# Attention weighed for two heads at once by column tiles of TensorE, with smaller pieces of maxima and of weight splits

### What does this kernel compute?

```python
def attention(q, k, v, k_length):          # q = layernorm(x), k = v = ctx_2048
    s = SCALE * jnp.log(k_length.astype(jnp.float32))[:, None, None, None]
    attn = jnp.einsum('bhdq,bhdk->bhqk', qh, kh)          # 32 heads, d = 64, 512 x 512
    attn = jax.nn.softmax(s * attn, axis=-1)
    return jnp.einsum('bhqk,bhdk->bhdq', attn, vh)

x = x + attention(_layernorm(x), ctx, ctx, itok)
xt = _layernorm(x).reshape(2048, 512)
h, u = xt @ w1[e], xt @ w3[e]
y = (silu(h) * u) @ w2[e]                  # routed by sigmoid(xt @ gate_w.T), top 2, and shared
x = x + routed + shared
```

### What does the change do?

Values are weighed for both heads of a pair at once: each head's product has 64 stationary columns and writes its own half of the rows of one `ps_o`. The sums become products of their own with 32 columns of ones, in four column tiles of `ps_d` (two heads, two halves of the chunks), which a small product with `half_sum` adds after VectorE has turned them. Sums and numerators of a pair are taken once, a pair later. Maxima go one bank at a time. All fp32r products of a step now stand ahead of the weighing. The statistics of a pair are taken a step earlier, those of the second layernorm a pair later, so that three tiles instead of two are turned by TensorE at the end. The shared expert's weights are split in 11 pieces over as many steps. `probs` is doubled, in memory that `xt` and `x_rows` use later.

```diff
+def weight_pieces(weights):
+    rows = weights["last_rows"]
+    last = weights["f"][2].shape[1] - 1
+    return [(part, c, P) for part in range(2) for c in range(weights["f"][part].shape[1])] + \
+           [(2, m, rows if m == last else P) for m in range(last + 1)]
...
-    v_t = [sb(f"v_t{p}", [P, KC, 3, DH]) for p in range(2)]
-    probs = [sb(f"probs{p}", [P, KC, L]) for p in range(2)]
+    v_t = [sb(f"v_t{p}", [P, KC, 2, DH]) for p in range(2)]
+    probs = [[xt[:, :, (NT - KC) * P:NT * P], keep["x_rows"][:, :, :]],
+             [sb(f"probs{p}", [P, KC, L])[:, :, :] for p in range(2)]]
...
 # GpSimd, pair
             if within(i, 0, 3):
-                if not isinstance(i, int) or i >= 2:
-                    pool.wait_ge(rstd2_made, i - 1)
                 queries(i + 1, 1, calls)
+            if not isinstance(i, int) or i >= 2:
+                tile_sigma(i - 2, calls)
+            if within(i, 0, 4):
+                queries(i + 2, 0, calls)
             if not isinstance(i, int) or 1 <= i < NT - 1:
                 add_attention(i - 1)
-            if within(i, 0, 4):
-                queries(i + 2, 0, calls)
-            if not isinstance(i, int) or i >= 1:
-                tile_sigma(i - 1, calls)
...
 # ScalarE
-        def numerators(i, p):
-            act.wait_ge(pv_done, 2 * i + p + 1)
+        def numerators(i):
+            act.wait_ge(pv_done, i + 1)
             if not isinstance(i, int) or i >= 1:
                 act.wait_ge(attn_made, i)
-            rows = head_rows[p]
-            nc.scalar.activation(numer[rows, :], ps_o[p][rows, :], ACT.Copy).then_inc(numer_made, 1)
+            nc.scalar.activation(numer[:, :], ps_o[:, :], ACT.Copy).then_inc(numer_made, 1)
...
 # VectorE
-        def take_max(i, p, half):
-            dve.wait_ge(max_ready, 2 * (2 * i + p) + half + 1)
-            nc.vector.tensor_reduce(qmax[p][:, 2 * half:2 * half + 2], ps_max[:, :, :], AX.X, ALU.max).then_inc(max_taken, 1)
+        def take_max(i, p, c):
+            dve.wait_ge(max_ready, 4 * (2 * i + p) + c + 1)
+            nc.vector.tensor_reduce(qmax[p][:, c:c + 1], ps_max[:, c % 2, :], AX.X, ALU.max).then_inc(max_taken, 1)
-        def turn_sums(i, p):
-            nc.vector.transpose(sums_t[head_rows[p], :], ps_o[p][head_rows[1 - p], :]).then_inc(sums_turned, 1)
+        def turn_sums(i):
+            nc.vector.transpose(sums_t[:, :], ps_d[:, :]).then_inc(sums_turned, 1)
+        def invert(i):
+            dve.wait_ge(sums_added, i + 1)
+            nc.vector.reciprocal(recip_col[:, :], ps_d[:, 0:L // 32]).then_inc(recip_made, 1)
...
 # TensorE
+        def max_scores(i, p, c):
+            if c == 0:
+                pe.wait_ge(klo_made, 2 * i + p + 1)
+                pe.wait_ge(qhi_made, 2 * i + p + 1)
+            if c >= 2 or p or not isinstance(i, int) or i >= 1:
+                pe.wait_ge(max_taken, 4 * (2 * i + p) + c - 1)
+            if c == 1 and (p or not isinstance(i, int) or i >= 1):
+                pe.wait_ge(row_made, 2 * i + p)
+            nc.tensor.matmul(ps_max[:, c % 2, :], q_hi[p][:, bass.ts(c, P)], k_hl[p][:, :], start=True,
+                             stop=True).then_inc(max_ready, 1)
...
-                last = nc.tensor.matmul(ps_o[p][:, :], v_t[b][:, c, p:p + 2, :], probs[p][:, c, :], start=c == 0,
-                                        stop=c == KC - 1)
+            for p in range(2):
+                nc.tensor.matmul(ps_o[head_rows[p], :], v_t[b][:, c, p, :], probs[b][p][:, c, :], start=c == 0,
+                                 stop=c == KC - 1)
+        def add_halves(i):
+            pe.wait_ge(sums_turned, i + 1)
+            nc.tensor.matmul(ps_d[:, 0:L // 32], half_sum[:, :], sums_t[:, 0:L:32], start=True,
+                             stop=True).then_inc(sums_added, 1)
+        def sum_up(i, b, half):
+            if half == 0:
+                if not isinstance(i, int) or i >= 1:
+                    pe.wait_ge(recip_made, 2 * i - 1)
+                else:
+                    pe.wait_ge(gate_made, 1)
+            for p in range(2):
+                for j in range(2):
+                    at = (2 * p + j) * 32
+                    last = nc.tensor.matmul(ps_d[at:at + 32, :], ones_f[:, 0:32], probs[b][p][:, 2 * half + j, :],
+                                            start=half == 0, stop=half == 1)
+            if half:
+                last.then_inc(pv_done, 1)
-        def step(i, p, b, turns):
+        def step(i, p, b):
             following = (i, 1) if p == 0 else (i + 1, 0)
+            weighed = (i, b) if p else (i - 1, 1 - b)
+            some = p or not isinstance(i, int) or i >= 1
+            if within(i, p, 2):
+                max_scores(i + 1, p, 0)
             if within(i, p, 1):
                 scores_high(*following)
             if within(i, p, 2):
-                max_scores(i + 1, p, 0)
+                max_scores(i + 1, p, 1)
             if within(i, p, 1):
                 scores_low(*following)
-            weigh_values(i, p, b, [0])
             if within(i, p, 2):
-                max_scores(i + 1, p, 1)
-            weigh_values(i, p, b, [1, 2, 3])
+                max_scores(i + 1, p, 2)
+                max_scores(i + 1, p, 3)
+            if p and within(i, p, -3):
+                add_halves(i - 1)
+            if some:
+                weigh_values(*weighed, 2 * (1 - p))
+                weigh_values(*weighed, 2 * (1 - p) + 1)
+                sum_up(*weighed, 1 - p)
             if within(i, p, 2):
                 spread_row(i + 1, p)
```

More of the change, by code:

```diff
@@ L148, in attention_block @@
     ps_s = ctx.enter_context(nc.psum_tensor("ps_s", [P, KC, L], F32))
-    ps_o = [ctx.enter_context(nc.psum_tensor(f"ps_o{p}", [P, L], F32)) for p in range(2)]
+    ps_o = ctx.enter_context(nc.psum_tensor("ps_o", [P, L], F32))
+    ps_d = ctx.enter_context(nc.psum_tensor("ps_d", [P, L], F32))
     len_landed = sem("len_landed")
@@ L271, in _ @@
             load_part(sp, weights, n, w, w_landed[n])
-        for i in range(4, 6):
-            load(i, i % 2)
-            store(i - 4, i % 2, i % 2)
+        load(4, 0)
+        load(5, 1)
+        store(0, 0, 0)
         with sp.Fori(1, (NT - 4) // 2) as k:
@@ L278, in _ @@
                 load(k * 2 + (4 + b), b)
-                store(k * 2 + b, b, b)
-        for t in range(NT - 4, NT - 2):
+                store(k * 2 + (b - 1), 1 - b, 1 - b)
+        for t in range(NT - 5, NT - 3):
             store(t, t % 2, t % 2)
-        for t, b in ((NT - 2, 2), (NT - 1, 0)):
+        for t, b in ((NT - 3, 2), (NT - 2, 1), (NT - 1, 0)):
             sp.wait_ge(xhat_made, t + 1)
@@ L391, in _ @@
         with pool.Fori(2, NT - 2) as i:
-            pair(i, i * 2 + 3)
-        calls = (NT - 2) * 2 + 3
+            pair(i, i * 2 + 2)
+        calls = (NT - 2) * 2 + 2
         pair(NT - 2, calls)
         pair(NT - 1, calls + 1)
-        tile_sigma(NT - 1, calls + 2)
+        for t in range(2):
+            tile_sigma(NT - 2 + t, calls + 2 + t)
     @block.scalar
@@ L416, in max_row, with exponents @@
             act.wait_ge(row_ready, 2 * i + p + 1)
[L417 to L421, removed]
+            nc.scalar.activation(q_lo[p][DH:DH + 1, :], ps_max[0:1, 1, :], ACT.Copy).then_inc(row_made, 1)
+        def exponents(i, p, b):
+            if not isinstance(i, int) or i >= 2:
+                act.wait_ge(pv_done, i - 1)
             for half in range(2):
@@ L440, in tile_norm @@
             if not isinstance(t, int) or t >= 1 and b < 2:
-                before = min(t, NT - 2) if isinstance(t, int) else t
+                before = min(t, NT - 3) if isinstance(t, int) else t
                 act.wait_ge(xhat_stored, 16 * before)
@@ L451, in step @@
         def step(i, p, b):
-            if within(i, p, -1):
-                numerators(*((i - 1, 1) if p == 0 else (i, 0)))
+            if p and within(i, p, -3):
+                numerators(i - 1)
             if within(i, p, 1):
-                exponents(*((i, 1) if p == 0 else (i + 1, 0)))
+                exponents(*((i, 1, b) if p == 0 else (i + 1, 0, 1 - b)))
             if within(i, p, 3):
@@ L460, in step, with piece_high @@
                 max_row(i + 1, p)
[L461 to L466, removed]
+            if p == 0 and within(i, p, -6):
+                tile_norm(i - 3, 1 - b)
+            if p and within(i, p, -9):
+                tile_copy(i - 4)
+        def piece_high(n):
+            part, c, r = pieces[n]
             act.wait_ge(w_landed[part], part_sum(part))
-            split_high(nc, weights, part, 0, whi_made)
+            nc.scalar.activation(weights["hi"][0][part][0:r, c, :], weights["f"][part][0:r, c, :],
+                                 ACT.Copy).then_inc(whi_made, 1)
         act.wait_ge(consts_made, 1)
@@ L479, in _ @@
         act.wait_ge(scale_made, 1)
-        exponents(0, 0)
+        exponents(0, 0, 0)
         highs(1, 0)
         max_row(0, 1)
[L483 to L490, removed]
+        for i in range(8):
+            for p in range(2):
```

(139 more changed lines are left out.)

76 lines of the change are left out of this document (36 added, 40 removed).

### What did one profiled run look like?

The page is one execution under the profiler, slowest core; times in us unless marked ns, Lnnn a source line. Parts: engine busy times, 40 slices in busy tenths (PEclk is TensorE's granted clock), DMA queues, the critical chain, the costliest instruction groups (busy, mean ns, idle before and its releaser), DMA issues.

```text
span 672.2 us, 13227 instructions
## 1 busy us (share of the span) xinstructions
PE 637.6 (95%) x3676; PEld 527.2 (78%) x3676; DVE 547.8 (81%) x895; ACT 397.5 (59%) x589; POOL 290.4 (43%) x394
## 2 busy tenths in 40 slices
PE   2799989999999998999999999999999999999997
PEld 1566556666666656999989999999999999999996
DVE  5467988788888885696799899899899899895897
ACT  4568878878778864323555655655665665663320
POOL 5457877777777732003224324424434433312000
PEclk9799999999999997999999999999999999999999
DMA  6467344443444410034699999999999999963892
GB/s 204 140 203 229 114 125 126 133 134 115 134 133 124 126 62 32 1 129 143 203 278 288 310 293 280 303 299 281 307 273 300 305 290 298 288 226 107 301 374 95
DMA packets 88541, 136.28 MB, mean 203 GB/s; under 512 B 10840, under 2 KB 48728, under 8 KB 88512
## 3 DMA queue, kind: packets, MB, share of 16 engines
q1 hardware_dynamic: 81152, 111.79, 54.1%
q0 software_dynamic: 7360, 24.12, 10.9%
HBM read 99.70 MB, written 20.97 MB: 180 GB/s over the span
## 4 chain that ended last, share of the span: by engine, by line
PE 60%; DVE 3%; issue 1%; ACT 1%; POOL 0%; DVEq 0%; ACTq 0%; POOLq 0%
PE ps_h L1561 13%; PE ps_h L1562 12%; PE ps_h L1563 12%; PE ps_y L1581 6%; PE ps_y L1582 6%; PE ps_y L1583 6%; PE ps_o L713 1%; PE ps_r L1606 1%; PE ps_r L1639 1%; DVE g_f L1241 0%; PE ps_s L689 0%; DVE g_lo L1250 0%; PE ps_max L669 0%; DVE xt L50 0%; PE ps_s L697 0%
## 5 line engine op out<-in xcount | busy, mean ns | idle before, releaser
L1561 PE MATMUL ps_h<-x_hi,w_hi 128*128 128x256 f32 x744 | 210.7, 283 | 0.4 <-DVE g_f L1241 0.4
L1562 PE MATMUL ps_h<-x_lo,w_hi 128*128 128x256 f32 x744 | 210.1, 282 | 0.0
L1563 PE MATMUL ps_h<-x_hi,w_lo 128*128 128x256 f32 x744 | 209.2, 281 | 0.0
L1561 PEld LDWEIGHTS ps_h<-x_hi,w_hi 128*128 128x128 f32 x744 | 134.3, 181 | 4.6 <-issue 3.1
L1562 PEld LDWEIGHTS ps_h<-x_lo,w_hi 128*128 128x128 f32 x744 | 134.1, 180 | 1.3
L1563 PEld LDWEIGHTS ps_h<-x_hi,w_lo 128*128 128x128 f32 x744 | 134.9, 181 | 0.0
L713 PE MATMUL ps_o<-probs,v_t 128*128 128x512 f32 x256 | 119.8, 592 | 0.0
L548 DVE TENSOR_REDUCE qmax<-ps_max 128x2 fp32r<-128x1024 f32 x64 | 78.3, 1224 | 39.5 <-PE ps_max L669 38.1
L1041 POOL DMA_INDIRECT ys<-y_sb,slots_out x46 | 51.8, 1126 | 102.1 <-ACT y_sb L1152 92.6
L86 DVE TENSOR_TENSOR w_lo<-w_f,w_hi 128x1408 fp32r<-128x1408 f32 x50 | 79.5, 1630 | 1.3 <-ACT w_hi L75 1.3
L713 PEld LDWEIGHTS ps_o<-probs,v_t 128*128 128x128 f32 x256 | 48.5, 189 | 36.1 <-issue 31.9
(11 more groups left out here) (162 smaller groups left out, 1105.1 us busy)
## 6 DMA issues: line engine op xcount, KB each, us to landing
w_f<-in_L_ffn_w_dram SPq DMA_DIRECT2D x46, 704.0 KB, 4.5
w_f<-in_L_ffn_w_dram SPq DMA_DIRECT2D x23, 512.0 KB
xt<-x_rows SPq DMA_DIRECT2D x176, 64.0 KB
xd<-in_x_dram SPq DMA_DIRECT2D x64, 128.0 KB, 2.6
kd<-in_ctx_dram SPq DMA_DIRECT2D x64, 128.0 KB, 2.6
w_f<-in_L_ffn_w_dram SPq DMA_DIRECT2D x23, 192.0 KB
k_rows<-in_ctx_dram SPq DMA_DIRECT2D x64, 64.0 KB, 2.0
x<-in_x_dram SPq DMA_DIRECT2D x2, 2048.0 KB, 10.1
```

Of the source, the lines that this page charges most:

```text
L1561: nc.tensor.matmul(acc, hi[:, c, cols], x_hi[b][:, c, :], start=c == 0, stop=False)
L1562: nc.tensor.matmul(acc, hi[:, c, cols], x_lo[b][:, c, :], start=False, stop=False)
L1563: last = nc.tensor.matmul(acc, lo[:, c, cols], x_hi[b][:, c, :], start=False, stop=c == KC - 1)
```

### What were the times without the change?

| what | us |
|---|---|
| median of 3 runs | 673.34 |
| the profiled execution's own time | 674.02 |
| its span | 672.2 |
| TensorE busy | 637.6 (95%) |
| VectorE busy | 547.8 (81%) |
| ScalarE busy | 397.5 (59%) |
| GpSimd busy | 290.4 (43%) |

### Did it help?

The kernel now needs 0.92% more time.

The kernel after takes 679.9 us (median of 4 runs, 679.12 to 681.57), against 673.46 us of the kernel before on the same chip. The ratio is 1.0092 (95% interval 1.0068 to 1.0116): 6 us slower, where 658 us and a gain were forecast.

A forecast was written before the change was run, and what follows sets the result against it. The prediction took TensorE to pace the heads, with GpSimd's floor limiting the gain: 1.0 us less per pair, 16 us over 16 pairs, less 1 to 2 us at the hand-over, so 673.3 - 15 = 658 us, range 647 to 674.

The forecast's parts named there:

- TensorE sets the pace, it is busy 47 of 50 us.: In the heads, TensorE is the pacing engine, busy 47.1 of 50 us, ahead of ScalarE's 41.5, VectorE's 40.9 and GpSimd's 37.9.
- Column tiles save 1.6 us of TensorE per pair.: In the weighing, numerators fall from 7.0 to about 3.5 us per pair, new sums cost 1.8; TensorE saves about 1.6.
- GpSimd's floor is 13.2 to 13.5 us, so 1.0 us per pair is gained.: In the heads, GpSimd's work plus gaps limits the gain: a pair settles near 13.4 us, 1.0 us less.
- The maxima, which now open the step, may wait for GpSimd's low part of k; 1.2 us per head would give 686 us.: Rival in the heads: shorter weighing no longer covers the chain to the maxima; about 686 us; slower had chance 0.14.
- The hand-over gives 1 to 2 us back, the experts are untouched.: After the heads, a third tile to turn and adding halves cost 1 to 2 us despite shorter last weighing; experts unchanged.

### Why was the prediction wrong?

The main cause: the heads were never paced by the amount of TensorE's work, but by a loop of about 14.2 us per pair of heads through GpSimd, and the change put TensorE's four high products onto that loop. One part of the loop is 8.1 us of GpSimd's own serial work, from its low part of k of a pair's odd head to the scales and the low part of k of the next even head. The other runs from there over maxima, low products, exponents and ScalarE's high part of k to GpSimd's low part of the odd head. In the old order the high products ran before this chain reached TensorE; in the new order they stand behind the wait for it. With the old order of TensorE's step put back and all else of the change kept, the kernel took 674.7 us, 1.0015 of the time before, against 1.0092 with the change whole. With the new order alone in the kernel before, it took 685.6 us, 1.0204, and a pair rose from 14.2 to 15.1 us.

So the order is shown to cost about 5 of the 6 us. How it does so is shown in the kernel before, where a pair grew by the length of the four products at an undisturbed clock. In the kernel after it is more mixed: with the old order put back a steady pair fell only from 14.7 or 14.8 to 14.5 us, and 4 us of the 5.9 by which its last pair begins earlier come from two pairs in which TensorE, with the new order, ran at the lower clock behind a wait. That the kernel with the old order comes out at the time before is also a balance: its steady pairs are about 0.3 us longer than before, and the smaller pieces of weight splitting seem to give about 3 us back, by the traces alone.

**"TensorE sets the pace, it is busy 47 of 50 us."** This step failed. With half of the weighing left out of the kernel before, 3.5 us less of TensorE's work per pair, the undisturbed pairs still took 14.2 us, and the kernel became slower (684.1 us). A busy share of 94% says that an engine has little slack, not that the others wait for it. The sign was in the trace before: TensorE's maxima wait once per pair for ScalarE (7.1 us in 130), GpSimd has in each pair a stretch of 8.1 us with no wait but the short ones behind its own instructions, and ahead of the odd low part of k it waits for ScalarE.

**"Column tiles save 1.6 us of TensorE per pair."** The mechanism held, the size was too large: weighing, sums and the adding of halves take 5.9 us per pair where weighing alone took 7.0 us, about 1.0 us less. The numerators took 3.9 us where 3.5 were forecast, the sums 2.1 where 1.8 were. Two tiles of 64 columns ran 8 instructions in 1.94 us and four tiles of 32 in 1.06 us, against 0.43 us for each instruction over 128 columns, 3.4 us for 8. The Trainium skill, "TensorE: Matmul & The Clock Gate", Part 3, measured speedup, has 2.38 times for three column tiles; 1.8 times for two and 3.2 times for four here fit beside it.

**"GpSimd's floor is 13.2 to 13.5 us, so 1.0 us per pair is gained."** This was the term that was to limit the gain, and it was mis-sized. The floor was taken as work plus gaps of one engine. The true bound holds also what GpSimd must wait for inside the pair: of the 7.2 us of idle time ahead of its low parts of k the forecast counted the 2.2 us for scales and left out the 5.0 us for ScalarE. It stood at 14.2 us, so that there was nothing to gain. Where work leaves GpSimd matters more than how much: the same operations left out of the serial stretch of the kernel after took the pair from 14.7 or 14.8 down to 13.6 to 13.9 us and the whole to 667.0 us (0.9872 of before, 15 us less than the change whole); left out of the kernel before, where they stand ahead of the wait for ScalarE, they left the pair at 14.2 us (672.0 us, 0.9972) and only lengthened that wait from 0.7 to 1.8 us.

**"The maxima, which now open the step, may wait for GpSimd's low part of k; 1.2 us per head would give 686 us."** This way to the other side was named, and a wait did come at that instruction, 1.3 to 2.1 us long. But it was to end the chain over exponents and ScalarE's high part of k, which leads to the odd head; there TensorE has no such wait. It comes at the even head, once per pair, behind GpSimd's serial work, and what makes it costly are the high products behind it, which the forecast did not look at. A pair grew by 0.5 us; the forecast's 2.4 us of waiting less 1.6 us saved are 0.8. That this rival has the right sign is therefore in part luck; its chance was too small all the same.

**"The hand-over gives 1 to 2 us back, the experts are untouched."** The experts are untouched, TensorE is busy 359.3 of 360 us there in both kernels. The hand-over gave back only 0.3 us: from the last pair's even low part of k to the end it is 443.8 us before and 444.1 us after.

The granted clock explains a part of the loss that the steady pair of 14.7 us does not. In the kernel before it is 1.00 from 50 to 240 us; in the kernel after it fell to about 0.50 near 55, 134 and 222 us (0.96 on average over the same stretch), each time behind a wait of TensorE for GpSimd's low part of k (3.79, 1.85 and 1.67 us). Of the 6 us that the second half of the heads is longer, eight pairs at 0.5 us are 4 us. How much the clock makes was not tested by itself; over the whole launch both kernels have the same mean clock, 0.987.

Open is what bounds the pair at 14.5 us when both the old order and the shorter serial stretch are put into the kernel after (673.9 us, 0.9992). GpSimd then waits in every head, and TensorE waits for VectorE's single-bank maxima, 5.1 us in 60; no run took that wait away.

### What carries over to other kernels?

In a pipeline over several engines, follow one period of it before pricing a change: begin at an instruction that recurs, list what ended each idle time up to its next turn, and look for the stretch in which nothing but the engine's own order holds it. Work taken from the busiest engine is worth nothing if it does not lie on that loop, and instructions put between two links of the loop can cost their full length though every engine has slack (four products of 0.95 us together cost 0.9 us per pair in the kernel before). In an in-order queue, what needs nothing from the late arrival belongs ahead of the wait for it.

### What did the runs show of the hardware?

TensorE made idler ran slower: with half of the weighing left out, its granted clock was 0.93 from 50 to 240 us against 1.00, four low products took 1.91 us instead of 1.10 after an idle time of 1.79 us, and the kernel became 9 us slower (1.0138) although nothing was added. 1.91 against 1.10 us is what the lower of the two levels (1.2 and 2.4 GHz) costs such a group. The Trainium skill, "TensorE: Matmul & The Clock Gate", Part 1, says that the gate follows how busy the array has been; the trace agrees. The sum over a long stretch does not decide it, though: with 166.7 us busy of 190 in both, the kernel after had 0.96 and the kernel before with the new order 1.00.

GpSimd's low part of k took 1.27 us in one place of the loop and 1.72 us in another. In the kernel after without the scale of the second layernorm, the long one lies beside the multiplication by which VectorE divides:

```profile
196.31 0.69 DVE L585 TENSOR_TENSOR attn<-numer,recip 128x512 f32<-128x512 f32 x1
196.41 1.72 POOL L351 TENSOR_TENSOR k_hl<-kd,k_hl 64x512 fp32r<-64x512 f32 x1 [0.17 <-POOL rstd L337]
```

The Trainium skill, "GPSIMD Engine Reference", section 8, says that GpSimd shares its SBUF interfaces with VectorE and that there is contention with VectorE's instructions that have two SBUF inputs. This multiplication has two, and the trace agrees: the low part is 0.45 us longer. In the kernel after the same multiplication meets a small operation of GpSimd's serial stretch instead (128x2, at 202.71 us), which takes 0.63 us there and 0.26 us alone. What this contention is worth in the whole time was not tested.
